# One attention and expert layer: the causal mask inside VectorE's maximum, the output projection in token order, and ten chunks a head placed anew

### What does this kernel compute?

```python
# T, M = 1024, 256 tokens and features; H, D = 16 heads of 128; E = 16 experts, two a token, one shared
q, k, v = (einsum('btm,hmd->bthd', x, w) for w in (w_aq, w_ak, w_av))
q, k = rope(q), rope(k)                       # halves of D turned by cos and sin
s = einsum('bihd,bjhd->bhij', q, k) / D - 1e30 * (i < j)
o = einsum('bhij,bjhd->bihd', softmax(s), v)
r = einsum('bihd,hdm->bim', o, w_ao)
x = layernorm(x + r)
x = layernorm(x + experts(x))                 # top two of 16 and a shared one
```

### What was edited?

The mask leaves TensorE: VectorE adds a bfloat16 mask, writes the negated masked scores to SBUF and takes their minimum in one instruction, and ScalarE's exponential reads them there; a score bank is free when that instruction is done. The output projection is computed head by head with tokens on the partitions, in pieces of 256 columns, and VectorE multiplies by the reciprocals of the row sums as it adds a piece to x, which is kept in place. The transposes that spread the reciprocals, the multiplication of the output by them and the turning of the result at the start of the expert part go. The multiplication by cos reads PSUM in place of SBUF. The ten chunks a head (four of q and k, two of v, four of the projection) go to steps 0, 1, 3, 4, 5 and 7, behind the turned tiles.

```diff
+PROJECTED = {0: "q0", 1: "k0", 3: "q1", 7: "k1"}
+ROTATED = {1: "k1", 2: "q0", 3: "k0", 5: "q1"}
+VALUES = {3: 0, 4: 1}
+PROJECTED_OUT = {0: 0, 1: 1, 4: 2, 5: 3}
...
-    rotated = [sb(f"rotated{s}", [P, W]) for s in range(2)]
+    rotated = [sb(f"rotated{s}", [P, W]) for s in range(4)]
...
+    def qk_bank(i):
+        return {0: S_ps[0][:, W:T], 3: S_ps[1][:, W:T]}.get(i, C_ps[:])
+    def o_bank(i):
+        return {1: S_ps[1][:, W:T], 5: C_ps[:]}.get(i, O_ps[:])
... (ScalarE)
+        def high_out(f, g):
+            act.wait_ge(values_full, 2 * f + g + 1)
+            nc.scalar.activation(OT[0][:, g * W:(g + 1) * W], O_ps[:], ACT.Copy).then_inc(o_hi, 1)
...
-                nc.scalar.activation(spread[:], turn_ps[SPREAD[i] % 2][:], ACT.Copy).then_inc(turn_hi, 1)
...
-                nc.scalar.activation(probs[:, i % 4, 0:w], S_ps[i % 2][:, 0:w], ACT.Exp,
+                nc.scalar.activation(probs[:, i % 4, 0:w], probs[:, i % 4, 0:w], ACT.Exp, scale=-1.0,
                                      bias=neg_max[:, i:i + 1], accum_out=row_sum[:, i:i + 1]
                                      ).then_inc(probs_ready, 1)
+            if v:
+                high_values(v[0], C_ps[:], (fs // 2 + 1) % 2, v[1])
+            if qk:
+                read_qk(qk[0], qk_bank(i), qk[1], qk[2])
... (VectorE)
-                nc.vector.tensor_tensor(rotated[slot][:], flat[slot][:], cos[:, half * W:(half + 1) * W],
-                                        ALU.mult).then_inc(cos_done, 1)
+            nc.vector.scalar_tensor_tensor(dst[:], bank, 1.0 / D if kind[0] == "q" else 1.0,
+                                           cos[:, half * W:(half + 1) * W], ALU.mult, ALU.mult
+                                           ).then_inc(cos_done, 1)
...
-                nc.vector.tensor_tensor(r_acc[:, c, w * W:(w + 1) * W], bank,
-                                        r_acc[:, c, w * W:(w + 1) * W], ALU.add).then_inc(other_read, 1)
+        def add_out(c, bank, number):
+            dve.wait_ge(o_full, number)
+            for a in range(2):
+                t = 2 * c + a
+                ins = nc.vector.scalar_tensor_tensor(r_acc[:, t], bank[:, a * M:(a + 1) * M], recip[:, t:t + 1],
+                                                     r_acc[:, t], ALU.mult, ALU.add)
+            ins.then_inc(o_added, 1)
...
-                nc.vector.tensor_reduce(neg_max[:, i:i + 1], S_ps[i % 2][:, 0:(i + 1) * P], AX.X, ALU.max,
-                                        negate=True).then_inc(max_ready, 1)
+                nc.vector.tensor_tensor_reduce(out=probs[:, i % 4, 0:w], in0=S_ps[i % 2][:, 0:w],
+                                               in1=mask[:, T - w:T], scale=-1.0, scalar=-MASKED,
+                                               op0=ALU.add, op1=ALU.min, accum_out=neg_max[:, i:i + 1]
+                                               ).then_inc(max_ready, 1)
...
-                nc.vector.tensor_tensor(o_buf[:], O_ps[:], spread[:], ALU.mult).then_inc(o_scaled, 1)
... (TensorE)
+        def project_out(c, bank, slot):
+            for a in range(2):
+                t = 2 * c + a
+                ins = three(pe, bank[:, a * M:(a + 1) * M], [OT[b][:, t * P:(t + 1) * P] for b in range(2)],
+                            [w_o[b][slot][:] for b in range(2)], True, True)
+            ins.then_inc(o_full, 1)
...
         def scores(f, fs, i):
-            need(pe, probs_ready, NT * f + i - 1)
+            need(pe, max_ready, NT * f + i - 1)
...
-            pe.matmul(S_ps[i % 2][:, w - P:w], ident_b[:], mask[:], start=False, stop=True
-                      ).then_inc(scores_full, 1)
+            ins.then_inc(scores_full, 1)
...
+            if turning and g is None:
+                pe.wait_ge(probs_ready, NT * f + i - 1)
+                for k, part in TURNS[i]:
+                    turn(f, fs, tile, k, part)
+            if v and i == 3:
+                chunk_read(rotation_no(f, "k0"))
+                pe.wait_ge(v_split, p + 2)
+                values_of(v[0], C_ps[:])
+            if qk:
...
+                pe.wait_ge(qk_split, f + 2)
+                project(qk[0], qk_bank(i), (fs + 1) % 2)
+            if o:
+                if i == 5 and at < H - 2:
+                    pe.wait_ge(values_lo, 2 * f + 6)
...
+                pe.wait_ge(o_parted, 2 * f - 1 + i // 4)
+                project_out(o[0], o_bank(i), (fs - 1) % 2)
+            if v and i == 4:
+                pe.wait_ge(values_lo, 2 * f + 5)
...
+                values_of(v[0], C_ps[:])
...
-                for a in range(GT):
-                    col = recip[:, g * GT + a:g * GT + a + 1]
-                    ins = pe.transpose(turn_ps[k % 2][:, a * P:(a + 1) * P], col.to_broadcast([P, P]), ident[:])
...
-        for n in range(4):
-            kind = ["o00", "o10", "o01", "o11"][n]
...
-            chunk(kind, first_banks[n], 0, 0)
+        project_out(2, C_ps[:], (H - 1) % 2)
+        project_out(3, S_ps[0][:, W:T], (H - 1) % 2)
... (expert part)
-                ordered(nc.vector.tensor_tensor(x1[:, both, 0:M], banks[b][:].rearrange("p (t m) -> p t m", m=M),
-                                                x1[:, both, 0:M], ALU.add))
...
-        turn_back(r_acc, r_turned, False)
```

More of the change, by code:

```diff
@@ L54 @@
 ROTARY_BASE = 1250
[L59 to L64, removed]
+TURNS = {0: [(0, 0), (1, 1)], 1: [(2, 0), (3, 1)], 2: [(4, 0)], 3: [(5, 0)],
+         4: [(6, 0)], 5: [(7, 0)], 6: [(8, 0), (9, 1)], 7: [(10, 0), (11, 1)]}
+NTURN = 12
+LATE = 4
 def place_of(i):
@@ L82, in three, with turn_no @@
     return eng.matmul(out, a[1], b[0], start=False, stop=stop)
-def event_no(f, k):
+def turn_no(f, k):
     if isinstance(f, int) and f <= 0:
         return max(0, k + 1 - LATE) if f == 0 else 0
[L89 to L96, removed]
+    return NTURN * f + k + 1 - LATE
 def valued_at(f, i):
@@ L126, in rotated_at, with qk_at, v_at, o_at @@
     at = f if isinstance(f, int) else 1
-    if i % 2 or i == 0 and at == 0 or at >= H or at == H - 1 and i > 0:
+    if i not in ROTATED or i == 1 and at in (0, H) or i > 1 and at >= H - 1:
         return None
[L129 to L134, removed]
+    if i == 1:
+        return "k1", fs % 2, rotation_no(f - 1, "k1")
+    return ROTATED[i], (fs + 1) % 2, rotation_no(f, ROTATED[i])
+def qk_at(f, i):
     at = f if isinstance(f, int) else 1
-    if at >= H - 1 or at == 0 and i % 2:
+    if at >= H - 1 or i not in PROJECTED:
         return None
[L141 to L147, removed]
+    return PROJECTED[i], rotation_no(f, PROJECTED[i]), 2 * f + 3 + KINDS.index(PROJECTED[i]) // 2
+def v_at(f, fs, i):
+    at = f if isinstance(f, int) else 1
+    if at >= H - 2 or i not in VALUES:
+        return None
+    return 2 * (fs % 2) + VALUES[i], 2 * f + 5 + VALUES[i]
+def o_at(f, i):
+    at = f if isinstance(f, int) else 1
+    if at == 0 or i not in PROJECTED_OUT:
+        return None
+    return PROJECTED_OUT[i], 4 * f - 3 + PROJECTED_OUT[i]
+def attention(nc, ctx, x, wq, wk, wv, wo, cos_t, sin_t, rows_in, x_place, r_store):
     def sb(name, shape, dt=F32):
@@ L288, in step @@
                              zero_row[:].unsqueeze(1).to_broadcast([P, count, M])).then_inc(rows_zeroed, 16)
[L289 to L295, removed]
+            if i == 7 and at + 1 < H:
+                sp.wait_ge(o_split, f + 1)
+                load_o(f + 1)
+            if i == 1 and fs % 2 == 1 and at // 2 + 2 < H // 2:
+                sp.wait_ge(v_split, p + 2)
+                load_v(p + 2)
         sp.wait_ge(spared, 2)
         attend_walk(sp, step)
[L300 to L304, removed]
         sp.dma_start(rows_in[:, M:M + 1].rearrange("(j p) o -> p (j o)", p=P).bitcast(I32), spare[:],
@@ L362, in step @@
             at = f if isinstance(f, int) else 1
-            ch, before = chunk_at(f, p, fs, i), rotated_at(f, fs, i)
+            qk, before = qk_at(f, i), rotated_at(f, fs, i)
             if before:
                 low_rotated(*before)
[L366 to L371, removed]
+            if qk:
+                rotate(*qk)
+            if i == 1 and at == 0:
+                low_v(1)
+            if i == 7 and fs % 2 == 1 and at // 2 + 2 < H // 2:
+                low_v(p + 2)
+            if i == 3 and at < H:
+                low_o(f, fs % 2)
             if i == 5 and at + 2 < H:
@@ L389, in _, with read_qk, high_values @@
                                  ACT.Copy).then_inc(xT_hi, 1)
[L391 to L397, removed]
+        def read_qk(kind, bank, number, use):
             slot = "qk".index(kind[0])
-            if not isinstance(nth, int) or nth > 2:
-                act.wait_ge(rope_sum, nth - 2)
+            act.wait_ge(qk_full, number)
+            if use > 1:
+                act.wait_ge(swap_in[slot], 32 * (use - 1))
             nc.scalar.activation(flat[slot][:], bank, ACT.Copy, scale=1.0 / D if kind[0] == "q" else 1.0
                                  ).then_inc(flat_ready, 1)
+        def high_values(v, bank, slot, number):
+            act.wait_ge(v_full, number)
```

(137 more changed lines are left out.)

218 lines of the change are left out of this document (76 added, 142 removed).

### Where does the old version spend its time?

One profiled execution on the slowest core, in us unless ns is written; L12 is line 12 of the kernel. 1 busy time (PEld: TensorE's weight loads), 2 busy tenths in 40 slices (PEclk: granted clock), 3 DMA queues, 4 the chain that ended last, 5 costly groups with the idle time before them and its releaser, 6 DMA issues. The chain is left out here.

```text
span 662.7 us, 10740 instructions
## 1 busy us (share of the span) xinstructions
PE 576.7 (87%) x3483; PEld 489.0 (74%) x3484; DVE 464.7 (70%) x864; ACT 377.0 (57%) x868; POOL 357.1 (54%) x296
## 2 busy tenths in 40 slices
PE   6699999999999999999999999999987567389840
PEld 5578888888888888888878888888775445378830
DVE  2876778786866878687878677786754777755546
ACT  2466756574656666565746565565654254546644
POOL 3486666566656656665667565565510106625552
PEclk9999999999999999999999999999999878779975
DMA  6331322131313213121312132221130326745534
GB/s 207 94 80 49 80 49 64 49 80 48 78 34 97 48 48 80 48 65 49 81 47 51 47 98 54 58 49 47 41 65 0 98 72 194 220 94 154 158 124 131
DMA packets 62883, 53.55 MB, mean 81 GB/s; under 512 B 13953, under 2 KB 52881, under 8 KB 62833
## 3 DMA queue, kind: packets, MB, share of 16 engines
q1 hardware_dynamic: 60576, 46.74, 27.6%
q0 software_dynamic: 2256, 6.17, 2.6%
HBM read 24.81 MB, written 11.30 MB: 54 GB/s over the span
## 5 line engine op out<-in xcount | busy, mean ns | idle before, releaser
L534 DVE TENSOR_TENSOR PT_diag<-turn,PT_diag 128x128 fp32r<-128x128 f32 (+3 forms) x128 | 61.7, 482 | 70.4 <-ACT PT_diag L433 70.3
L433 ACT ACTIVATE PT_diag<-turn 128x128 fp32r<-128x128 f32 (+3 forms) x128 | 55.9, 437 | 94.2 <-PE turn L650 94.2
L333 POOL TENSOR_TENSOR QT<-rotated,QT 128x512 fp32r<-128x512 f32 x32 | 41.6, 1298 | 121.0 <-ACT QT L408 121.0
L521 DVE TENSOR_REDUCE neg_max<-S 128x1 f32<-128x128 f32 (+7 forms) x128 | 95.2, 744 | 5.1 <-PE S L633 5.0
L442 ACT ACTIVATE probs<-S,neg_max 128x128 f32<-128x128 f32 (+7 forms) x128 | 95.3, 744 | 2.8 <-DVE neg_max L521 2.2
L479 DVE TENSOR_TENSOR rotated<-flat,x_place 128x512 f32<-128x512 f32 x64 | 67.6, 1057 | 39.5 <-ACT flat L402 39.5
L348 POOL TENSOR_TENSOR swapped<-swapped,x_place 128x512 f32<-128x512 f32 x60 | 91.8, 1530 | 3.8 <-DMA swapped<-flat 3.8
L650 PE MATMUL turn<-ident_a,probs 128*128 128x128 f32 x576 | 87.3, 274 | 5.6 <-DVE PT_full L534 2.9
L352 POOL TENSOR_TENSOR rotated<-rotated,swapped 128x512 f32<-128x512 f32 x60 | 77.9, 1298 | 9.0 <-POOL swapped L348 0.5
L629 PE MATMUL S<-KT,QT 128*128 128x512 f32 (+1 forms) x192 | 75.4, 393 | 6.1 <-ACT probs L442 5.6
L650 PEld LDWEIGHTS turn<-ident_a,probs 128*128 128x128 f32 x576 | 68.1, 140 | 14.2 <-ACT probs L442 4.0
(11 more groups left out here) (272 smaller groups left out, 1659.0 us busy)
## 6 DMA issues: line engine op xcount, KB each, us to landing
swapped<-flat SPq DMA_DIRECT2D x128, 128.0 KB, 2.3
x_rows<-rows_in SPq DMA_DIRECT2D x31, 128.0 KB, 2.1
rows_in<-zero_row SPq DMA_DIRECT2D x15, 256.0 KB, 3.2
raw_qk<-L_attn_w_aq SPq DMA_DIRECT2D x16, 128.0 KB, 2.4
raw_qk<-L_attn_w_ak SPq DMA_DIRECT2D x16, 128.0 KB, 2.4
raw_v<-L_attn_w_av SPq DMA_DIRECT2D x16, 128.0 KB, 2.5
raw_o<-L_attn_w_ao SPq DMA_DIRECT2D x8, 256.0 KB, 3.2
raw<-L_ffn_Wu SPq DMA_DIRECT2D x16, 128.0 KB, 2.6
```

Source lines behind the costliest of these rows:

```text
L333: nc.gpsimd.tensor_tensor(lo, raw, hi.bitcast(F32), ALU.subtract).then_inc(ready, 1)
L433: nc.scalar.activation(out, turn_ps[k % 2][:, 0:n * P].rearrange("p (a b) -> p a b", a=n), ACT.Copy).then_inc(turn_hi, 1)
L521: nc.vector.tensor_reduce(neg_max[:, i:i + 1], S_ps[i % 2][:, 0:(i + 1) * P], AX.X, ALU.max, negate=True).then_inc(max_ready, 1)
L534: nc.vector.tensor_tensor(turned_place(1, (i - 2) % NT, part)[0], turn_ps[k % 2][:, 0:n * P].rearrange("p (a b) -> p a b", a=n), hi.bitcas ...
```

### How fast was the old version?

| What | Before |
|---|---|
| median time of three runs | 667.62 us |
| the profiled execution: its time, its span | 664.44 us, 662.7 us |
| busy over the span: PE, DVE, ACT, POOL | 576.7, 464.7, 377.0, 357.1 us |
| granted TensorE clock over the span | 0.953 (1.00 from 136 to 519 us, 0.80 from 519 us on) |
| first score product of one head, and of the last head | 140.94 us, 476.96 us |
| last values product, last addition of the attention, first addition in the expert part | 512.49, 518.31, 520.68 us |
| one step from a product of 512 columns to the next, and of 256 columns | 0.23 us, 0.12 us |
| the four additions of x in the expert part (L1110), on the chain that ended last | 0.70, 0.70, 0.61, 0.70 us |

### What happened to the run time?

The kernel now needs 3.8% less time.

The changed kernel takes 642.20 us, the median of four runs (640.41 to 644.31), against 667.25 us before (four runs, 664.94 to 669.51). The ratio is 0.9621, with a 95% interval of 0.9595 to 0.9648. The profiled executions took 664.44 us before and 641.92 us after, with spans of 662.7 and 640.2 us, so the two traces differ by 22.5 us, less than the 25.05 us of the medians: the execution traced before was faster than any of the four whose median is given.

The account below looks back on a forecast made before the run. The prediction took TensorE to bound the attention: about 1.6 us a head less 0.3 us for waits, 19 to 20 us over fifteen heads, plus 7 us at the ends, 26.5 us in all, so 641 us (630 to 655 us).

Parts of the forecast that it names:

- the spreads with the slow product behind them: TensorE, each head: two groups of four spreading transposes and a slow first product go, about 0.8 us together.
- the mask: TensorE, each head: eight mask products of 0.04 us and the slow product that follows go, 0.3 to 1.0 us.
- the smaller projection products: TensorE, each head: 24 products of 0.12 us replace 12 of 0.23 us, costing 0.1 us more.
- new waits: Bank C, steps 3 to 5 of a head: waits behind ScalarE's copy and VectorE's subtraction take back 0.3 us.
- 1.6 us ahead of the waits: TensorE, each head: gain from spreads and mask less the added projection time, about 1.6 us before new waits.
- twelve heads between 140.94 and 476.96 us: Attention before the change: twelve heads were said to pass in this window, 28.0 us each.
- both instructions: VectorE: multiplication by cos falls from 1057 to about 680 ns; the new one-pass maximum stays near 744 ns.
- Its strongest way to a slower kernel: VectorE: two-pass maximum adds 6 us a head, TensorE stalls, about 675 us; slower by over 1% had chance 0.04.
- behind the last values: After the last values product: one multiplication and two of four chunks of 1.4 us go, about 2.5 us.
- the start of the expert part: The wait for the turned output and four additions of 0.6 to 0.7 us leave the chain, about 3.5 us.
- the last head: The last head waits often; an earlier free score bank gives perhaps 1 us.
- the sum of 26.5 us: Whole kernel: 19.5 us from fifteen heads plus 7 us from the ends, giving 641 us.

### Why the prediction held, and what it missed

**The main cause.** TensorE sets the pace of the attention, and slots left it. TensorE was busy for 143.43 of 145 us before and is for 143.53 of 145 us after, with a head of 30.59 us before and 28.93 us after, 1.66 us less. Put back alone on the changed kernel, the eight products a head that add the mask cost 0.47 us a head (649.95 us in all for 642.20 us), and the eight transposes that spread the reciprocals over the partitions 0.84 us a head (658.46 us), though the result needed neither. That is 1.31 of the 1.66 us. The other 0.35 us were not isolated one by one. The trace shows in that place that the wait of the spreading transposes is gone (0.46 us in the mean of a head), that a wait of 0.30 us at a turned tile has come, that the projection in products of 256 columns takes 0.10 us more, and that fewer products follow an instruction of another kind, behind which they are slow (about 0.31 us for 0.23 us). For the last, one run has a number: with the turned tiles moved back behind the chunks on all three engines the slots of a head took 28.88 us, for 28.63 us.

**The size per head.** The prediction counted 0.8 us for the spreads with the slow product behind them, 0.3 to 1.0 us for the mask, 0.1 us back for the smaller projection products, and 0.3 us back for new waits, so 19 to 20 us over fifteen heads. Its 1.6 us ahead of the waits takes about 0.9 us for the mask, near the top of its own bounds. The four terms measured 0.84, 0.47, 0.10 and 0.30 us, so by them alone a head would have gained 0.91 us, not the 1.3 us counted and not the 1.66 us measured. The mask was worth about half of what was taken for it. On the other side the prediction left out that the spreading transposes themselves waited, 5.5 us over seven heads, which went with them, and the slow first products that the new order saves. For the new waits it had the size and not the place: bank C, which the two v chunks and one of the projection share, has none, and the turned tile of step 0 waits for an exponential. So fourteen heads gave 25.9 us; 2.9 us of that is v work which the fifteenth head no longer has and the first head now does, and 23.0 us are gain.

**The length of a head was misread.** The prediction spoke of twelve heads between 140.94 and 476.96 us and 28.0 us each. There are eleven, of 30.55 us. The sum did not use it, since it counted removed slots, but the pace after, 28.93 us, would have looked like a loss.

**VectorE did not become the pace.** The prediction was right on both instructions: the masked minimum in one pass takes 749 ns for 744 ns, plus 82 ns for its accumulator, and the multiplication by cos 690 ns for 1057 ns. Its strongest way to a slower kernel, a maximum that takes two passes and about 675 us, did not happen.

**The ends.** The prediction took 2.5 us from behind the last values, 3.5 us from the start of the expert part, and 1 us from the last head, 7 us. Measured were 2.08, 2.72 and 2.41 us, 7.2 us. The total is close by luck: two terms were too high and one too low. For the last head the prediction named the earlier free score bank: with the bank held as before the last head took 33.28 us for 33.13 us, so that is worth 0.15 us. What shortened it by 2.41 us are the slots again and the waits that hung on them: with the spreading transposes put back it took 35.34 us, with the mask products put back 34.12 us. Behind the last values, one multiplication of 0.7 us and two chunks of 1.4 us make 3.5 us and not 2.5 us; 2.08 us came, since TensorE now stands idle for 1.41 us until VectorE has made the low part of the output. In the expert part VectorE no longer waits for the turned output, but it now waits 1.37 us for the transposed router weights, since the load of the router's tensors lands at 502.5 us.

**What was missed: the first head.** The prediction had no term for it. The stretch up to the second head grew by 10.6 us; 2.9 us of that is the moved v work, and 7.7 us are loss (5.5 us by the trace of the run that put the old wait for the score bank back and left the rest of the first head as it is). TensorE waited 7.16 us for the low part of the second pair's v weights, which GpSimd made only behind two rotations. With that one subtraction moved ahead of them the kernel took 634.62 us for 642.20 us, and the wait fell to 0.60 us. So the sum of 26.5 us (19.5 and 7) was met by 23.0 + 7.2 - 7.7 = 22.5 us in the two traces and 25.05 us in the medians: the heads gave 3.5 us more than expected and the first head took 7.7 us. That 642.20 us lies so near the forecast of 641 us is partly luck, since these two misses have opposite signs.

**The order of the work.** The prediction gave it no weight beyond 0.3 us. Little of the gain comes from it (TensorE waited only 0.46 us a head before, and the order saves about 0.25 us of slots), but with the chunks in their new places it decides whether the gain comes through. With the turned tiles behind the chunks on all three engines a head takes 30.29 us and the kernel 660.05 us; with TensorE alone so, 32.47 us and 694.03 us, more than before the change. The earlier free score bank, in contrast, is worth nothing here: with the old wait the kernel took 640.38 us and a head the same 28.93 us. Not tried were the old places of the chunks with the new instructions, so what the placing by itself is worth stays open.

### What carries over to other kernels?

Where one engine is full for 99% of a stage, count the slots that leave it, with the slower first product behind each change of kind, and check the sum against the period between two equal events, counted carefully. Then walk through the first and the last pass: work that a change moves one pass earlier may need inputs that the start-up does not have yet, and a wait there costs its full length. When the order of work changes on one engine, change it on all that pass the same list, and look at what covers the latency of each hand-over: a step that loses its filler shows the wait at once.

### What did the runs show of the hardware?

The wait of TensorE in the first head cost more than its length. The granted clock fell while TensorE stood idle for 7.16 us (0.67 in the mean of that wait), and behind that products of 256 columns stood 0.21 us apart and those of 512 columns 0.43 us; later in the same kernel they stand 0.12 and 0.23 us apart. The stages of the kernel after (window, length, busy by engine, granted clock, DMA share, GB/s):

```profile
35.00:42.80 7.80, 0.66 (x4) 0.30 (x4) 3.22 (x9) 2.96 (x8) 6.55 (x6) 0.70 0.20 44
42.80:50.00 7.20, 7.18 (x32) 6.49 (x33) 1.75 (x3) 2.01 (x4) 1.60 (x2) 0.62 0.00 1
50.00:59.60 9.60, 9.60 (x61) 8.55 (x60) 6.90 (x16) 7.54 (x16) 6.61 (x6) 1.00 0.21 55
```

The granted clock, 0.62 of full speed in the mean of the stage behind the wait, mixes two levels, by the distances of the products: 1.2 GHz up to those at 48 us, and 2.4 GHz behind them. Twelve of 256 and six of 512 columns took 2.3 us more than at the full clock (12 x 0.09 + 6 x 0.20). The Trainium skill, "TensorE: Matmul & The Clock Gate", section "Back-to-back issue gap", gives for one product N / 1.2 ns at the low clock and N / 2.4 + 2.5 ns at the high one; worked out for 256 and 512 columns, that is 213 and 427 ns at the low clock, and 109 and 216 ns at the high one; the four distances agree with it within about 10%. The same section of the Trainium skill names about 131 ns for sustained products of 512 columns; here they stand 0.23 us apart, and the measurement decides.

VectorE's multiplication by cos did not get faster by doing less. Before, both of its inputs lay in SBUF. Five of its 64 cases began while GpSimd had no long instruction (over 0.5 us) under way, and took 679 to 695 ns. The other 59 began during one, and 57 of these ended 0.55 us behind the end of GpSimd's instruction, whether much or little of it was left. Two cases before, and one after, where one input is in PSUM (start us, us, instruction):

```profile
195.97 1.29 POOL L333 TENSOR_TENSOR w_qk<-raw_qk,w_qk 128x512 fp32r<-128x512 f32 x1
196.43 1.38 DVE L479 TENSOR_TENSOR rotated<-flat,x_place 128x512 f32<-128x512 f32 x1 [0.83 <-ACT flat L402]
...
264.64 1.28 POOL L352 TENSOR_TENSOR rotated<-rotated,swapped 128x512 f32<-128x512 f32 x1
265.68 0.78 DVE L479 TENSOR_TENSOR rotated<-flat,x_place 128x512 f32<-128x512 f32 x1 [0.61 <-ACT flat L402]
```

```profile
153.21 1.30 POOL L336 TENSOR_TENSOR w_v<-raw_v,w_v 128x512 fp32r<-128x512 f32 x1
153.49 0.69 DVE L478 SCALAR_TENSOR_TENSOR rotated<-C,x_place 128x512 f32<-128x512 f32 x1 [0.23 <-ACT flat L400]
```

After, 14 of the 64 began during such an instruction of GpSimd, and took 690 to 692 ns all the same; in the stage from 136 to 281 us each of the twenty takes 690 to 694 ns, for 781 to 1782 ns before. GpSimd's multiplication by sin, on the same tables, fell from 1530 to 1292 ns in the mean of the span. The Trainium skill, "SBUF — State Buffer", section "SBUF: two separate sides", says that an instruction of VectorE with two SBUF inputs and one of GpSimd that reads SBUF share a pair of ports, and that whichever starts first keeps the other out for its whole length. The two traces agree with it, by the 0.55 us above, though no run here changed the place of the input alone.
